# First attention's output projection: a later wait on stores, three split buffers, another order at both ends

### What does this kernel compute?

```python
out = jnp.einsum('bhgqk,bkhd->bqhgd', attn, v)     # 32 heads of 128, 4 x 256 queries
out = out.reshape(b, q_len, N_HEADS * HEAD_DIM)
return out @ Wo                                    # Wo: 4096 x 512
...
x = x + _L0_xattn_ref(_layernorm(x, axis=-1), ctx_4096, ...)
x = x + _L0_ffn_ref(_layernorm(x, axis=-1), ...)
```

### Which lines change?

The attention block no longer waits for its last stores; the projection's load queue does, ahead of the load of head 30. `o_part` moves to the outer scope. Head 0's low part is made before head 1 is scaled. The split operands get three buffers (raw and scaled ones keep two). The last two heads are multiplied tile by tile, head 30 and then head 31 for each tile.

```diff
-            o_part = sb("o_part", [P, 2, TOK])
+        o_part = ctx.enter_context(nc.sbuf_tensor("a_o_part", [P, 2, TOK], F32))
...
                 for r in range(UNITS + 3):
                     step(0, r)
-                for a in range(2):
-                    sp.wait_ge(o_stored[a], 16 * (UNITS // 2))
...
+    SPLITS = 3
...
-        o_hi, o_lo = sb("o_hi", [P, 2, TOKENS], F32R), sb("o_lo", [P, 2, TOKENS], F32R)
-        w_hi, w_lo = sb("w_hi", [P, 2, D], F32R), sb("w_lo", [P, 2, D], F32R)
+        o_hi, o_lo = sb("o_hi", [P, SPLITS, TOKENS], F32R), sb("o_lo", [P, SPLITS, TOKENS], F32R)
+        w_hi, w_lo = sb("w_hi", [P, SPLITS, D], F32R), sb("w_lo", [P, SPLITS, D], F32R)
...
                 sp.wait_ge(w_done, h - 1)
+                if h == HEADS - 2:
+                    for a in range(2):
+                        sp.wait_ge(o_stored[a], o_stores)
                 load_projection(sp, h)
...
-            for h in range(HEADS):
-                a = h % 2
+            def product(h, t):
+                a = h % SPLITS
+                hi, lo = o_hi[:, a, P * t:P * (t + 1)], o_lo[:, a, P * t:P * (t + 1)]
+                pe.matmul(ps_y[:, t, :], hi, w_hi[:, a, :], start=h == 0, stop=False)
+                pe.matmul(ps_y[:, t, :], hi, w_lo[:, a, :], start=False, stop=False)
+                return pe.matmul(ps_y[:, t, :], lo, w_hi[:, a, :], start=False, stop=h == HEADS - 1)
+
+            for h in range(HEADS - 2):
                 pe.wait_ge(o_done, h + 1)
                 pe.wait_ge(w_done, h + 1)
                 for t in range(TILES):
...
+                    mm = product(h, t)
+                mm.then_inc(head_ps, 1)
+            pe.wait_ge(o_done, HEADS)
+            pe.wait_ge(w_done, HEADS)
+            for t in range(TILES):
+                product(HEADS - 2, t)
+                product(HEADS - 1, t).then_inc(y_ps, 1)
...
                 act.wait_ge(w_loaded[a], 16 * (h // 2 + 1))
-                if h >= 2:
-                    act.wait_ge(head_ps, h - 1)
-                act.activation(w_hi[:, a, :], w_raw[:, a, :], ACT.Copy).then_inc(w_hi_done, 1)
+                if h >= SPLITS:
+                    act.wait_ge(head_ps, h - SPLITS + 1)
+                act.activation(w_hi[:, h % SPLITS, :], w_raw[:, a, :], ACT.Copy).then_inc(w_hi_done, 1)
...
             scale(0)
-            for h in range(HEADS):
+            low(0)
+            scale(1)
+            for h in range(1, HEADS):
                 if h + 1 < HEADS:
                     scale(h + 1)
                 low(h)
```

More of the change, by code:

```diff
@@ L940, in _, with output_projection_block @@
                 run(dve, step, 4)
-        output_projection_block(nc, held, x_res, stats, load_projection, o_raw, w_raw, inv_wide, o_loaded, w_loaded, inv_loaded)
-def output_projection_block(nc, held, x_res, stats, load_projection, o_raw, w_raw, inv_wide, o_loaded, w_loaded, inv_loaded):
+        output_projection_block(nc, held, x_res, stats, load_projection, o_raw, w_raw, inv_wide, o_loaded, w_loaded, inv_loaded,
+                                o_stored, 16 * (UNITS // 2))
+def output_projection_block(nc, held, x_res, stats, load_projection, o_raw, w_raw, inv_wide, o_loaded, w_loaded, inv_loaded, o_stored, o_stores):
     TILES, D = x_res.shape[1], x_res.shape[2]
     TOKENS, HEADS = TILES * P, 32
+    SPLITS = 3
     with ExitStack() as ctx:
@@ L971, in _ @@
                 pool.wait_ge(w_hi_done, h + 1)
-                pool.tensor_tensor(w_lo[:, h % 2, :], w_raw[:, h % 2, :], w_hi[:, h % 2, :].bitcast(F32), ALU.subtract).then_inc(w_done, 1)
+                pool.tensor_tensor(w_lo[:, h % SPLITS, :], w_raw[:, h % 2, :], w_hi[:, h % SPLITS, :].bitcast(F32), ALU.subtract).then_inc(w_done, 1)
         @block.tensor
         def _(pe):
-            for h in range(HEADS):
-                a = h % 2
+            def product(h, t):
[5 more added lines that the diff above has]
+            for h in range(HEADS - 2):
                 pe.wait_ge(o_done, h + 1)
@@ L994, in _ @@
                 act.wait_ge(w_loaded[a], 16 * (h // 2 + 1))
-                if h >= 2:
-                    act.wait_ge(head_ps, h - 1)
-                act.activation(w_hi[:, a, :], w_raw[:, a, :], ACT.Copy).then_inc(w_hi_done, 1)
+                if h >= SPLITS:
+                    act.wait_ge(head_ps, h - SPLITS + 1)
+                act.activation(w_hi[:, h % SPLITS, :], w_raw[:, a, :], ACT.Copy).then_inc(w_hi_done, 1)
                 act.wait_ge(scale_done, h + 1)
-                act.activation(o_hi[:, a, :], o_scaled[:, a, :], ACT.Copy).then_inc(o_hi_done, 1)
+                act.activation(o_hi[:, h % SPLITS, :], o_scaled[:, a, :], ACT.Copy).then_inc(o_hi_done, 1)
         @block.vector
@@ L1011, in low @@
             def low(h):
-                a = h % 2
+                a = h % SPLITS
                 dve.wait_ge(o_hi_done, h + 1)
-                dve.tensor_tensor(o_lo[:, a, :], o_scaled[:, a, :], o_hi[:, a, :].bitcast(F32), ALU.subtract).then_inc(o_done, 1)
+                dve.tensor_tensor(o_lo[:, a, :], o_scaled[:, h % 2, :], o_hi[:, a, :].bitcast(F32), ALU.subtract).then_inc(o_done, 1)
             scale(0)
-            for h in range(HEADS):
+            low(0)
+            scale(1)
+            for h in range(1, HEADS):
                 if h + 1 < HEADS:
```

### What does the profiler show before the change?

The page is one execution under the profiler, slowest core; times in us unless marked ns, Lnnn a source line. Parts: engine busy times, 40 slices in busy tenths (PEclk is TensorE's granted clock), DMA queues, the critical chain, the costliest instruction groups (busy, mean ns, idle before and its releaser), DMA issues. The chain is left out here.

```text
span 3198.3 us, 53821 instructions
## 1 busy us (share of the span) xinstructions
PE 3018.4 (94%) x18397; PEld 2679.7 (84%) x18397; DVE 2088.2 (65%) x3215; ACT 1736.0 (54%) x3299; POOL 945.1 (30%) x773
## 2 busy tenths in 40 slices
PE   8999998999999999999999999979889888999886
PEld 8888887899999999899998999978768778878665
DVE  3333333788888888788887888854443476666576
ACT  3323344676766666666666666632254355545363
POOL 0000121344444444444444444432100044322224
PEclk9999999999999999999999999999989889999899
DMA  7665695776777766677776777557574411100387
GB/s 252 216 216 199 207 289 196 152 160 161 162 163 156 164 157 159 153 161 161 161 159 153 161 160 158 126 158 244 167 264 151 136 42 41 28 26 28 123 300 259
DMA packets 395364, 522.17 MB, mean 163 GB/s; under 512 B 35356, under 2 KB 292684, under 8 KB 395112
## 3 DMA queue, kind: packets, MB, share of 16 engines
q1 hardware_dynamic: 392552, 510.57, 58.6%
q0 software_dynamic: 2560, 8.39, 0.8%
HBM read 238.15 MB, written 146.46 MB: 120 GB/s over the span
## 5 line engine op out<-in xcount | busy, mean ns | idle before, releaser
L707 POOL TENSOR_TENSOR a_t_lo<-a_turned,a_t_hi 128x512 fp32r<-128x512 f32 x512 | 649.2, 1289 | 940.0 <-ACT a_t_hi L836 940.0
L827 ACT ACTIVATE a_probs<-a_ps_s,a_neg_max 128x1024 f32<-128x1024 f32 (+1 forms) x512 | 529.6, 1034 | 475.2 <-DVE a_neg_max L879 472.4
L872 DVE TENSOR_REDUCE a_half_max<-a_ps_s 128x1 f32<-128x1024 f32 (+1 forms) x512 | 571.1, 1116 | 189.3 <-PE a_ps_s L724 185.3
L722 PE MATMUL a_ps_s<-a_k_buf,a_q_buf 128*128 128x512 f32 (+1 forms) x1024 | 419.8, 410 | 17.9 <-ACT a_probs L827 11.5
L723 PE MATMUL a_ps_s<-a_k_buf,a_q_buf 128*128 128x512 f32 (+1 forms) x1024 | 386.2, 377 | 0.0
L724 PE MATMUL a_ps_s<-a_k_buf,a_q_buf 128*128 128x512 f32 (+1 forms) x1024 | 385.2, 376 | 0.0
L908 DVE TENSOR_TENSOR a_x_lo<-a_ps_x,a_x_hi 128x512 fp32r<-128x512 f32 (+1 forms) x512 | 314.4, 614 | 107.7 <-ACT a_x_hi L845 107.7
L454 DVE TENSOR_TENSOR p_out<-p_ps_j,p_out 128x512 fp32r<-128x512 f32 (+3 forms) x196 | 153.1, 781 | 326.8 <-ACT p_out L383 326.8
L898 DVE STREAM_TRANSPOSE a_turned<-xn 128x512 f32<-128x512 f32 x512 | 357.7, 699 | 1.5 <-POOL a_t_lo L707 1.5
L383 ACT ACTIVATE p_out<-p_ps_j 128x512 fp32r<-128x512 f32 (+3 forms) x196 | 142.1, 725 | 339.5 <-PE p_ps_j L288 339.5
L722 PE MATMUL a_ps_o<-a_t_hi,a_v_buf 128*128 128x256 f32 x1024 | 298.8, 292 | 6.4 <-issue 3.9
(11 more groups left out here) (375 smaller groups left out, 7060.4 us busy)
## 6 DMA issues: line engine op xcount, KB each, us to landing
xn<-a_probs SPq DMA_DIRECT2D x1024, 128.0 KB, 3.4
a_q_all<-p_out SPq DMA_DIRECT2D x64, 512.0 KB
a_q_buf<-a_q_all SPq DMA_DIRECT2D x128, 256.0 KB, 3.3
a_k_buf<-a_k_all SPq DMA_DIRECT2D x64, 464.5 KB, 4.0
a_v_all<-p_out SPq DMA_DIRECT2D x56, 512.0 KB
d_w_raw<-e_wt_all SPq DMA_DIRECT2D x31, 768.0 KB, 6.6
a_k_all<-p_out SPq DMA_DIRECT2D x48, 384.0 KB
a_v_buf<-a_v_all SPq DMA_DIRECT2D x64, 256.0 KB
```

Of the source, the lines that this page charges most:

```text
L707: pool.tensor_tensor(t_lo[:, slot, :, :], turned[:, slot, :, :], t_hi[:, slot, :, :].bitcast(F32), ALU.subtract).then_inc(t_done, 1)
L722: pe.matmul(o, w_hi, m_hi, start=first, stop=False)
L827: act.activation(probs[j][u.a][:, lo:hi], s_flat[:, lo:hi], ACT.Exp, bias=neg_max[:, j:j + 1], scale=SCALE, accum_out=half_sum[:, bass.ds( ...
L872: dve.reduce_max(half_max[:, half:half + 1], s_flat[:, lo:hi], AX.X).then_inc(max_done, 1)
```

### What were the times without the change?

| | us |
|---|---|
| median of three runs | 3196.44 |
| the profiled execution's own time | 3200.05 |
| its span in the trace | 3198.3 |
| TensorE busy | 3018.4 (94%) |
| loads of the projection, median from issue to landing: inverses, outputs, weights | 4.2, 5.1, 5.3 |
| stores of the last two outputs, median from issue to landing | 6.2 |

### Faster or slower?

Run time stayed within half a per cent, down by 0.37%.

The changed kernel takes 3187.95 us (median of 6 runs, 3180.90 to 3189.94) against 3196.56 us before (6 runs): ratio 0.9963, with a 95% interval of 0.9949 to 0.9977. The medians are 8.6 us apart; the ratio says 11.8 us, and its interval is 7 to 16 us. The profiled execution took 3188.9 us, its span is 3187.2 us against 3198.3.

What follows compares the result with a forecast made beforehand. TensorE sets the pace in the middle of the projection (167.4 of 168 us busy), so only the ends can gain: 5.7 + 4.5 + 0.5 = 10.7 us, 3196.4 - 10.7 = 3185.7 us, between 3180.5 and 3191.5.

Steps and rivals of the forecast that it cites:

- the head: Start of the projection: an earlier block start (4.2 us) and an earlier, faster low part of head 0 (1.5 us), 5.7 us gained.
- the middle: Between the projection's two ends: the third split buffer takes some short waits and readies heads 30 and 31, about 0.5 us.
- The wait on the stores: Projection's start: the load queue waited 5.0 us for the last stores; without that the block starts earlier, 4.2 us gained.
- head 0's loads would bind: Projection's start: head 0's weights, issued at 2115.11, need about 5.3 us and land at 2120.4 or a little later.
- part loss: Projection's start: head 0's loads land only with head 1's, gain shrinks to 2 us; more likely than slower, no own chance.
- The order of the first splits: Projection's start: head 0's low part starts 1 us sooner and may run less beside GpSimd than its 2.28 us, 1.5 us gained.
- The tail: Projection's end: tiles leave TensorE every 1.36 us, DVE keeps up, one tile's 1.4 us is left of 5.9, 4.5 us gained.
- The third buffer: Projection: heads 30 and 31 both ready when their pair begins, and some short waits in between gone, about 0.5 us.
- The way to a slower kernel: Projection's middle: bunched loads bring operands 0.6 us late for 30 heads, 18 us in all, 3203.7 us; chance of slower 0.04.

### Why was the prediction right, and which of its terms were off?

The forecast was 3185.7 us, 10.7 us less, from three terms: 5.7 us at the head of the projection, 4.5 at its tail, 0.5 in between. The kernel took 3187.95 us; by the ratio it gained 11.8 us (7 to 16), by a second set of runs of the same kernel 13.4 us (9 to 18), and in the trace the projection's last statistics came 13.4 us sooner, 13.1 in the second trace. The direction and the causes hold; the head (7.1 us) and the middle (1.8 us) were sized too small. The stage gave 2.7 us more than was forecast. That the time still came out 2.2 us above the forecast comes from no term of the sum but from the rest of the program, whose length scatters by more than that.

**The main cause is idle time at the two ends of the stage: a wait on stores at its head, and a backlog of finished tiles at its tail.** With only the wait on the last stores moved, the kernel gained 7.0 us in the trace and had a ratio of 0.9975. With only the tail's order and the third buffer it gained 6.2 us, ratio 0.9979. With all of that together it gained 12.2 us, and the order of the first splits, put on top, made it 13.4.

**The wait on the stores.** It was said that the block could start 5.0 us sooner, but that head 0's loads would bind. The prediction's own landing of the weights, 2120.4, would leave 4.8 us; it took off more for head 1's loads beside them and counted 4.2. The block started 5.1 us sooner relative to the last copy, and its own start set the pace: the scaling of head 0 began with it, since its outputs had landed 0.1 us before, while the weights landed 0.5 us later, inside the scaling's time. The step that failed is that the prediction took the weights' landing as the start of everything, though the scaling does not read them. There was luck in it too, as 0.1 us is all that the outputs had to spare. The prediction's part loss, that head 0's loads land only with head 1's and the head gains 2 us, did not happen: with the old order of the splits, head 1's outputs still came about 2 us after the second scaling could have started. That the stores had been issued behind the loads was right: the last two took 7.2 and 5.3 us to land, where the median of all 128 was 3.0. The Trainium skill (DMA: Bandwidth & Descriptors, section Queues, rings and completion order) says that each DMA engine takes a queue's descriptors in ring order. The trace fits that, with six loads of 2.5 MB in all issued just ahead of the first of the two stores, but no run here tells that order from a plain sharing of the DMA engines.

**The order of the first splits.** Making head 0's low part before head 1 is scaled was said to free the first product by 1.5 us, by one microsecond of earlier start and a faster subtraction. From the scaling's start to the first product the trace went from 5.70 to 3.65 us, 2.05 less: the low part started 1.02 us sooner and took 1.25 us instead of 2.28. So both parts were right, and the second was counted at half its size. But with the wait moved, the order earns its place for another reason. With head 0's low part put back behind head 1's scaling, the first product came 2.11 us later although the low part took only 1.22 us: head 1's outputs are not there yet once the block starts early, and its scaling waits 2.12 us for them. This wait did not exist in the kernel before, where the 5 us of waiting had covered it. Part of the gain was given back: the products took 176.7 us instead of 175.8, with 13 instead of 9 products at the lower clock, so only 1.2 us arrived at the end. The Trainium skill (TensorE: Matmul & The Clock Gate, section What's actually happening) reports one kernel with 6, 11 or 14 slow matmuls from run to run. Here the number went with the idle time ahead of the first product: 9 in both traces with about 7 us, 13 in the three with 5 us, 13 or 14 in the three with 12 us. The only kernel traced twice had 13 both times, so no run here shows whether the number, and with it this 0.9 us, changes from run to run.

**The tail.** Tiles leaving TensorE every 1.36 us instead of 0.68, against DVE's 1.33 us per tile, were to leave one tile's 1.4 us behind the last product: 4.5 us gained. From the last product's end to the end of the last statistics it now took 1.45 us instead of 5.92: 4.5 us. This step was right in mechanism and size.

**The third buffer** was sized at 0.5 us, from no row. Alone it gave 1.5 us in the trace, by four short waits of TensorE, and a ratio of 0.9991 (0.9981 to 1.0002) that can't be told from none. Its real part is that the tile-by-tile order depends on it: with two buffers in the changed kernel 7.3 us were lost, since TensorE stood 3.2 us for head 31's low part, then ran 13 products at half clock (2.8 us more), and met some short waits. The way to a slower kernel that the prediction gave, operands that come late for 30 heads because the loads bunch, did not happen: TensorE worked 161.60 of 161.60 us in the middle.

**The time that did not arrive.** The first trace lost 2.4 of its 13.5 us (the last copy came 0.1 us sooner too) by the end of the program, in the second attention. It isn't a cost that the change brings each time: the second trace of the same kernel has 135.4 us in that stretch, not 138.5, and the six traces of the other kernels lie at 135.5 to 136.1 us (four, the kernel before among them) or at 138.1 and 138.4 us (two). What differs is the granted clock in that stretch, 0.68 against 1.00. What decides it was not tried. The three long stretches are all in kernels with both the early start and the new tail, so that the change makes the long form likelier is not excluded. Other parts of the program scatter as much: from the projection's last statistics to the end the eight traces have 875.1 to 885.4 us.

### What carries over to other kernels?

At the edge of two stages, look at which wait keeps the block from ending, and whether anything in the next block needs it at once: a wait on a store can move to just ahead of the first reader. Where a stage ends in accumulations into several banks and a slower engine must take each of them, let the last two rounds run bank by bank, so that the banks come free at the slower engine's pace; but have the operands of both rounds ready, because here a gap of 3.2 us ahead of them cost 6 us, the lower clock behind it included. Removing a wait uncovers the next one (here head 1's outputs), so reorder what stood behind it in the same change.

### What did the runs show of the hardware?

- Behind a stall of TensorE of 3.2 us, after 166 us of nearly steady products, its clock stood at the lower of its two levels (1.2 GHz, a granted clock of 0.50) instead of the upper (2.4 GHz); the next 13 products of 512 columns came every 0.44 us instead of 0.227.
- A later first product can cost less than its delay: with the first product 2.11 us later, the clock rose 3.7 instead of 5.4 us behind it, and 0.9 us came back.
- Subtractions and scalings of DVE and GpSimd did not run side by side here. Whichever began second took longer by about the overlap: DVE 2.28 us instead of 1.22 with 1.20 us of overlap in the kernel before, GpSimd 2.15 us instead of 1.27 with 1.01 us of overlap when head 0's low part was put back behind head 1's scaling (spans on GpSimd are rough).
- The same program's second attention took 135.4 us in one execution and 138.5 us in another, with a granted clock of 1.00 and 0.68 in one stretch of 10 us; those 3.1 us are a quarter of what this change gains. Such a change is measured by marks inside the stage, not by the span of one trace.
